# Graph attention over sorted neighbour lists: x carried in the key/value rows, and the weighing of values split between two engines

**Profiler page.** One profiled execution on the slowest core, in us unless ns is written; L12 is line 12 of the kernel. 1 busy time (PEld: TensorE's weight loads), 2 busy tenths in 40 slices (PEclk: granted clock), 3 DMA queues, 4 the chain that ended last, 5 costly groups with the idle time before them and its releaser, 6 DMA issues. The chain is left out here.

```text
span 515.5 us, 5410 instructions
## 1 busy us (share of the span) xinstructions
PE 403.9 (78%) x1568; PEld 233.0 (45%) x1582; DVE 317.4 (62%) x801; ACT 164.6 (32%) x481; POOL 237.3 (46%) x226
## 2 busy tenths in 40 slices
PE   5989999969989998787699229488697792299970
PEld 2334443323334443364457117366475571177660
DVE  1116043251521436777998999698986974999930
ACT  2222222211223320033235103435355361223680
POOL 2000000000056025775068778788787777787320
PEclk9989999988989999799799759979899898679996
DMA  9999999999999999999996503897678784767010
GB/s 294 402 413 403 404 413 410 350 364 409 407 409 355 370 394 412 404 407 407 405 348 216 176 7 96 268 308 229 215 239 273 238 301 168 240 187 251 27 40 14
DMA packets 55119, 150.46 MB, mean 292 GB/s; under 512 B 14942, under 2 KB 20062, under 8 KB 55088
## 3 DMA queue, kind: packets, MB, share of 16 engines
q1 hardware_dynamic: 25376, 69.35, 35.2%
q0 software_dynamic: 20640, 59.90, 34.3%
q10 hardware_dynamic: 9072, 20.84, 10.4%
HBM read 137.64 MB, written 21.25 MB: 308 GB/s over the span
## 5 line engine op out<-in xcount | busy, mean ns | idle before, releaser
L469 POOL DMA_INDIRECT arena<-kv_table,near x114 | 126.2, 1107 | 61.2 <-issue 33.2
L545 PE MATMUL bank<-w,xT 128*128 128x512 f32 x256 | 118.5, 607 | 1.5 <-DMA w<-in_L_gnn_Wks_dram 1.5
L598 PE MATMUL bank<-ident,arena 128*128 128x128 f32 x456 | 65.6, 303 | 59.3 <-DVE arena L1042 59.1
L433 POOL DMA_INDIRECT order_table<-rec,rank x32 | 33.0, 1031 | 150.2 <-DVE rank L948 140.8
L598 PEld LDWEIGHTS bank<-ident,arena 128*128 128x128 f32 x456 | 59.2, 158 | 66.8 <-issue 62.4
L996 DVE TENSOR_TENSOR row<-arena,bank 128x1024 f32<-128x1024 f32 (+5 forms) x34 | 65.8, 1936 | 20.3 <-DMA arena<-kv_table,near 14.7
L521 PE MATMUL bank<-arena,digit 128*128 128x512 bf16 x242 | 65.6, 410 | 12.0 <-DVE arena L861 11.3
L861 DVE TENSOR_TENSOR arena<-arena,ident 128x128 f32<-128x128 f32 x32 | 9.3, 290 | 105.2 <-DMA arena<-in_adj_dram 105.2
L583 PE MATMUL bank<-w,xT 128*128 128x512 f32 x128 | 67.2, 651 | 5.5 <-DVE lg L1027 4.5
L545 PEld LDWEIGHTS bank<-w,xT 128*128 128x128 f32 x256 | 47.9, 197 | 50.3 <-issue 49.8
L1042 DVE TENSOR_TENSOR arena<-arena,pr 128x1536 f32<-128x1536 f32 (+2 forms) x48 | 67.0, 1424 | 1.1
(11 more groups left out here) (87 smaller groups left out, 338.7 us busy)
## 6 DMA issues: line engine op xcount, KB each, us to landing
arena<-in_adj_dram SPq DMA_DIRECT2D x128, 512.0 KB, 18.9
kv_table<-row ACTq DMA_DIRECT2D x32, 512.0 KB, 7.5
row_x<-in_x_dram ACTq DMA_DIRECT2D x31, 128.0 KB, 7.0
arena<-kv_table,near POOLq DMA_INDIRECT x114, 5.5
w<-in_L_gnn_Wks_dram SPq DMA_DIRECT2D x2, 256.0 KB, 4.1
w<-in_L_gnn_Wvs_dram SPq DMA_DIRECT2D x2, 256.0 KB, 5.0
w<-in_L_gnn_Wqs_dram SPq DMA_DIRECT2D x2, 256.0 KB, 17.7
wo_sb<-in_L_gnn_Wo_dram SPq DMA_DIRECT2D x1, 512.0 KB, 7.4
```

The lines of the kernel that those rows point to most:

```text
L433: nc.gpsimd.indirect_dma_start(order[:, :], bass.IndirectOffsetOnAxis(ap=rank[:, i:i + 1], axis=0), rec[:, i, :], None).then_inc(order_out ...
L469: nc.gpsimd.indirect_dma_start(gathered(t)[:, a, :], None, kv[:, :], bass.IndirectOffsetOnAxis(ap=near[:, place, 1 + a:2 + a], axis=0), bo ...
L545: last = nc.tensor.matmul(banks[KV + 2 * (n % 2) + j][:], xT[:, n % 2, c, :], w[:, c, j * HK:(j + 1) * HK], start=(c == 0), stop=(c == DC ...
L598: last = nc.tensor.matmul(banks[OT_PS[t % 2]][:, k * P:(k + 1) * P], v[:, a, HK + k * P:HK + (k + 1) * P], ident[:], start=(a == 0 and k = ...
```

**Old kernel.**

- time, median of 3: 517.09 us (516.56 to 519.72)
- profiled execution: its time, its span: 517.27 us, 515.5 us
- TensorE busy: 403.9 us (78%)
- VectorE busy: 317.4 us (62%)
- ScalarE busy: 164.6 us (32%)
- GpSimd busy: 237.3 us (46%)
- moved by DMA: 150.46 MB, mean 292 GB/s

**Reference program.**

```python
adj = jnp.maximum(adj, jnp.eye(n))
keys    = jnp.einsum('nj,hjk->hnk', x, Wks)       # x: 4096 x 256, Wks: 8 x 256 x 64
queries = jnp.einsum('nj,hjk->hnk', x, Wqs)
values  = jnp.einsum('nj,hjk->hnk', x, Wvs)
atts = jnp.einsum('hqk,hmk->hqm', queries, keys) / 64 ** 0.5
atts = softmax(atts - 1e16 * (1 - adj), axis=-1)
y = jnp.einsum('hqm,hmk,hko->qo', atts, values, Wo)
out = layernorm(x + y)
```

**Patch.**

- Rows of the table: for the first 2048 nodes 4 KB (key, value) as before; for the other 2048 nodes 5 KB (x, key, value). Four DRAM-to-DRAM copies on GpSimd's queue put x into the wide rows while the tiles are projected.
- A node is no longer marked as its own neighbour in the adjacency; its own row is slot 0, gathered by its own number. In the first 16 tiles x is still gathered by itself (eight tiles of it ahead); in the other 16 one gather brings x, key and value of the node.
- The gather of a tile's own row is issued two tiles ahead (`SELF_AHEAD`), the other slots in their turn. Gathered tiles, projected rows and adjacency buffers share one space, laid out anew.
- In tiles of three slots or more ScalarE multiplies some slots by their weights, head by head (64 columns at a time): 3 of 12, 1 of 5, 4 or 3; 24 of 114 in all. VectorE does the rest.
- TensorE's order within a tile: x of the tile after next is turned before `project_sum`, and its query comes after it; the residual is added by transposing the turned x back.

```diff
-    SLOTS = 25
-    MORE = 8
+    SELF_AHEAD = 2
+    SHARE = [c // 4 if c > 3 else c // 3 for c in CAP]
...
+            for c in range(X_COPIES):
+                pool.wait_ge(xT_ps, 5 * c + 1)
+                part = slice(c * HALF // X_COPIES, (c + 1) * HALF // X_COPIES)
+                nc.gpsimd.dma_start(wide[part, 0:D], x[HALF:, :][part, :]).then_inc(x_copied, 16)
...
+            def fetch_self(t):
+                own_kv = bass.IndirectOffsetOnAxis(ap=rec[:, ORDER[t], 0:1], axis=0)
+                own = bass.IndirectOffsetOnAxis(ap=own_row[:, ORDER[t], 0:1], axis=0)
+                pool.wait_ge(near_ok, 4 * (t // GT) + 4)
                 pool.wait_ge(adj_used, SCANNED[t])
+                if max(ROOM[t][1], t - RING + 1) > 0:
+                    pool.wait_ge(pv_ps, max(ROOM[t][1], t - RING + 1))
+                if X_FIRST <= t < GT:
+                    fetch_x(t)
+                if t < GT:
+                    nc.gpsimd.indirect_dma_start(gathered(t)[:, 0, :], None, kvx[:, :], own_kv).then_inc(self_in[t % RING], 16)
+                else:
+                    nc.gpsimd.indirect_dma_start(with_x(t), None, kvx[:, :], own).then_inc(self_in[t % RING], 16)
...
             for t in range(T + LAG):
+                if t + SELF_AHEAD < T and not GT - SELF_AHEAD <= t < GT:
+                    fetch_self(t + SELF_AHEAD)
                 if t < T:
-                    fetch(t)
-                while asked <= ahead(t):
-                    fetch_x(asked)
-                    asked += 1
+                    fetch_others(t)
...
+            def weigh(t):                       # ScalarE
+                v = gathered(t)
+                act.wait_ge(probs, t + 1)
+                for a in range(CAP[t] - SHARE[t], CAP[t]):
+                    for h in range(H):
+                        part = v[:, a, HK + h * KD:HK + (h + 1) * KD]
+                        last = nc.scalar.activation(part, part, ACT.Copy, scale=pr[:, t % SIDES, a, h:h + 1])
+                    last.then_inc(weighted_act, 1)
...
             for v in range(T + 2):              # ScalarE
                 if v < T:
                     weights(v)
+                if 1 <= v <= T:
+                    weigh(v - 1)
                 if v >= 2:
                     join(v - 2)
...
             for v in range(T + 1):              # TensorE
                 if v:
                     accumulate(v - 1)
+                if v + 2 < T:
+                    turned(v + 2)
                 if late_tile(v) is not None:
                     pack(late_tile(v))
+                if v:
+                    project_sum(v - 1)
                 if v + 2 < T:
                     query(v + 2)
-                if v + 3 < T:
-                    turned(v + 3)
-                if v:
-                    project_sum(v - 1)
```

More of the change, by code:

```diff
@@ L44, in graph_attention_resnorm_kernel @@
     LIMITS = [(0, 1, 12), (1, 3, 5), (3, 6, 4), (6, 10, 3), (10, 15, 2), (15, 16, 1)]
+    WIDE = 2 * HK + D
     ORDER = [15, 12, 7, 13, 3, 10, 2, 9, 11, 0, 14, 5, 4, 8, 1, 6] + [GT + i for i in (2, 11, 12, 8, 4, 3, 10, 13, 1, 0, 5, 6, 14, 9, 7, 15)]
@@ L52, in graph_attention_resnorm_kernel, with scanned_from @@
     BUFFERS = 8
+    BUFFER = [(t - 2) % BUFFERS if t < FIRST_LATE else BUFFERS - 2 + t % 2 for t in range(T)]
     PARTS = 4
-    BUFFER = [t % BUFFERS if t < FIRST_LATE else t % 2 for t in range(T)]
     USES = [BUFFER[:t + 1].count(BUFFER[t]) for t in range(T)]
     LAST_USE = [max([e for e in range(t) if BUFFER[e] == BUFFER[t]], default=-1) for t in range(T)]
-    SLOTS = 25
-    MORE = 8
+    PIECE = 6
+    UNITS = 159
+    POOL = UNITS * D
+    SLOT_UNITS = 2 * HK // D
+    FIRST_UNIT = PIECE * HK // D
+    ADJ_0 = POOL - BUFFERS * N
+    EARLY_UNITS = UNITS - 2 * N // D
     MORE_FROM = 12
-    PER = N // (2 * HK)
+    X_FIRST = 8
+    X_COPIES = 4
+    SELF_AHEAD = 2
+    ROW_UNITS = 4 * SLOT_UNITS
     def rooms():
-        user = [-1] * (SLOTS + MORE)
+        user = [-1] * UNITS
+        for i in range(X_FIRST // 2):
+            user[ROW_UNITS + i] = X_FIRST // 2 + i
         plan = []
         for t, c in enumerate(CAP):
[L69 to L72, removed]
+            size = 1 + c * SLOT_UNITS
+            n = UNITS if t >= MORE_FROM else EARLY_UNITS
+            a = min(range(FIRST_UNIT, n - size + 1), key=lambda a: (max(user[a:a + size]), a))
+            plan.append((a, max(user[a:a + size]) + 1))
+            user[a:a + size] = [t] * size
         return plan
     ROOM = rooms()
[L77 to L83, removed]
+    assert all(ROOM[t][1] <= max(t - 2, 0) for t in range(T))
+    def scanned_from(a, b):
+        return max([t for t in range(T) if a * D < ADJ_0 + (BUFFER[t] + 1) * N and b * D > ADJ_0 + BUFFER[t] * N], default=-1) + 1
+    SCANNED = [scanned_from(ROOM[t][0], ROOM[t][0] + 1 + CAP[t] * SLOT_UNITS) for t in range(T)]
     WEIGHED = 3
+    SHARE = [c // 4 if c > 3 else c // 3 for c in CAP]
     BATCH = 4
@@ L100, in graph_attention_resnorm_kernel @@
     HALF = N // 2
-    kv = nc.dram_tensor("kv_table", (N, 2 * HK), fp32, kind="Internal").ap()
+    PIECES = HALF * SLOT_UNITS + HALF * (SLOT_UNITS + 1)
+    kvx = nc.dram_tensor("kvx_table", (PIECES, D), fp32, kind="Internal").ap()
     order = nc.dram_tensor("order_table", (N, 1 + NEAR), i32, kind="Internal").ap()
@@ L115, in graph_attention_resnorm_kernel @@
         ident = sb("ident", [P, P])
+        others = sb("others", [P, P])
         digit = sb("digit", [P, DIGITS, P], bf16)
@@ L124, in graph_attention_resnorm_kernel @@
         nodes = sb("nodes", [P, T], i32)
-        w = sb("w", [P, DC, 3 * HK])
+        w = sb("w", [P, DC, HK])
         wo_sb = sb("wo_sb", [P, HC, D])
         eps = sb("eps", [P, 1])
[L129 to L132, removed]
+        space = sb("space", [P, POOL])
+        xT = sb("xT", [P, SIDES, DC, P])
         keys = sb("keys", [P, BATCH, SEGS * 8], i32)
@@ L151, in graph_attention_resnorm_kernel @@
         near = sb("near", [P, T, 1 + NEAR], i32)
-        mask = sb("mask", [P, T, NEAR])
+        mask = sb("mask", [P, T, 1 + NEAR])
         crowd = sb("crowd", [P, 2 * len(BATCHES)])
@@ L156, in graph_attention_resnorm_kernel @@
         flag = sb("flag", [P, 1], i32)
-        spent = row[:].rearrange("p b c -> p (b c)")
-        prod = spent[:, 0:PIECE * HK].rearrange("p (a c) -> p a c", c=HK)
-        later_x = spent[:, (SIDES - 1) * 2 * HK:].rearrange("p (u d) -> p u d", d=D)
+        prod = space[:, 0:PIECE * HK].rearrange("p (a c) -> p a c", c=HK)
+        row = space[:, 0:SIDES * 2 * HK].rearrange("p (b c) -> p b c", c=2 * HK)
+        row_x = space[:, SIDES * 2 * HK:SIDES * WIDE].rearrange("p (b d) -> p b d", d=D)
+        w_kv = space[:, SIDES * WIDE:SIDES * WIDE + DC * 2 * HK].rearrange("p (c k) -> p c k", c=DC)
+        assert SIDES * WIDE + DC * 2 * HK <= ADJ_0
         lg = sb("lg", [P, SIDES, CAPS[0], H])
@@ L166, in graph_attention_resnorm_kernel @@
         oT_sb = sb("oT_sb", [P, HC, P])
+        own_row = sb("own_row", [P, T, 1], i32)
         joined_sb = sb("joined_sb", [P, RESULTS, D])
@@ L174, in graph_attention_resnorm_kernel @@
         shift = sb("shift", [P, SIDES, 1])
[L176 to L179, removed]
+        logits = space[:, POOL - 2 * N:POOL - N]
+        kT = space[0:KD, POOL - N:POOL]
+        spare = space[:, 0:POOL - 2 * N]
         taken = [0]
@@ L214, in graph_attention_resnorm_kernel @@
         wk_in = sem("wk_in")
+        x_copied = sem("x_copied")
+        x_alone = [sem(f"x_alone{i}") for i in range(RING)]
         wv_in = sem("wv_in")
@@ L227, in graph_attention_resnorm_kernel @@
         ident_ok = sem("ident_ok")
+        others_ok = sem("others_ok")
         before_zero = sem("before_zero")
@@ L249, in graph_attention_resnorm_kernel @@
         weighted = sem("weighted")
+        weighted_act = sem("weighted_act")
         oT_copied = sem("oT_copied")
@@ L278, in graph_attention_resnorm_kernel @@
         kv_in = [sem(f"kv_in{i}") for i in range(RING)]
-        xq_in = [sem(f"xq_in{i}") for i in range(RING)]
+        self_in = [sem(f"self_in{i}") for i in range(RING)]
         given = [sem(f"given{i}") for i in range(RESULTS)]
@@ L322, in graph_attention_resnorm_kernel, with with_x @@
         adj_v = adj.rearrange("(t p) (h m) -> t h p m", p=P, h=2)
-        kv_v = kv.rearrange("(t p) c -> t p c", p=P)
+        bare = kvx[0:HALF * SLOT_UNITS, :].rearrange("(n a) d -> n (a d)", a=SLOT_UNITS)
+        wide = kvx[HALF * SLOT_UNITS:, :].rearrange("(n a) d -> n (a d)", a=SLOT_UNITS + 1)
+        kv_halves = (bare, wide[:, D:])
+        kv_tiles = [half.rearrange("(t p) c -> t p c", p=P) for half in kv_halves]
         order_g = order.rearrange("(g i p) c -> g p i c", i=GT, p=P)
-        kv_h = kv.rearrange("(t p) (g k) -> p t g k", p=P, k=KD)
-        kv_b = kv.rearrange("(b t p) (g k) -> b p t g k", p=P, t=4, k=KD)
+        kv_h = [half.rearrange("(t p) (g k) -> p t g k", p=P, k=KD) for half in kv_halves]
```

(130 more changed lines are left out.)

16 lines of the change are left out of this document (7 added, 9 removed).

**Effect.** The kernel now needs 5.2% more time.

| | before | after |
|---|---|---|
| time, median | 517.49 us (516.56 to 519.72) | 544.28 us (544.19 to 544.61) |
| ratio | | 1.052, 95% interval 1.0484 to 1.0557 |
| span of the profiled execution | 515.5 us | 542.4 us |
| VectorE, ScalarE, GpSimd busy | 317.4, 164.6, 237.3 us | 306.2, 208.7, 213.3 us |

The account below looks back on a forecast made before the run. DMA was taken to bound the kernel to about 260 us, then GpSimd's issuing and VectorE almost equally to about 475 us. Forecast: 517 - 13 (gathers) - 14 (weighing) + 5 (copies) + 8 (ScalarE) = 503 us, range 487 to 519 us.

Parts of the forecast that it names:

- The sum: Whole kernel: 517 us before, less 13 for gathers and 14 for weighing, plus 5 for copies and 8 for ScalarE: 503 us.
- instructions times 1.4 us: GpSimd, second half: a gather costs 1.107 us and about 0.29 us of issue; 16 fewer gathers remove 22 us.
- The gathers of x, 13 us back: Second half: 16 gathers fewer give back at most VectorE's idle 9.9 and 16.3 us; half counted, 13 us.
- VectorE's weighing, 14 us off: VectorE weighs 114 slots in 67.0 us, 0.588 us each; 24 slots fewer take 14 us off its path.
- 8 us for ScalarE: In tiles of three or four slots ScalarE's turn, with the wait for TensorE's transposes, comes near VectorE's: 8 us added.
- The net of 6 us: Weighing of slots: 14 us taken off VectorE's path, against 8 us added for ScalarE's turn.
- The rival named as the strongest: ScalarE's weighing chains 20 tiles, about 2 us more each; copy delays first gathers 8 us: about 525 us; slower by over 1%: 0.15.
- The price of one ScalarE operation: ScalarE's 192 operations of 64 columns: about 0.35 us each, from 295 and 601 ns for 1 and 256 columns; 67 us in all.
- The copies, 5 us: Copying 2.1 MB of x into the wide rows while DMA is full adds about 5 us at 406 GB/s.
- the 14 us forecast: Whole kernel: the gain forecast for the change, from 517 us to 503 us.

**Why the prediction was wrong.**

**Main cause.** The change asks for a tile's own row two tiles ahead, and GpSimd issues in order. Where the room of that later tile is still in use, GpSimd stands still, and the other rows of the current tile, whose rooms are free, and the second sort stand behind it. GpSimd waited 68.2 us for rooms where it had waited 18.4, 37.6 us of it in one wait, ahead of the tile with 12 slots. With the lookahead set from two tiles to none, and all else of the change kept, the kernel took 511.05 us instead of 544.28. With the lookahead out and only its waits left in their places it took 539.21 us, so waits without early gathers cost 28 us; about half of these went by another way than in the change (15.3 us of waiting for the counts of the second sort).

The waits of VectorE say how. Against the version without lookahead it waited 27.0 instead of 0.4 us for gathered rows and 17.1 instead of 7.6 us for the second lists, 36 us more in the two, and the spans differ by 33.1 us.

**The sum, 517 - 13 - 14 + 5 + 8 = 503 us.** The prediction held that GpSimd's issuing and VectorE's work bound the second part almost equally and that the change relieves both. The step that failed is that the sum has no term for the lookahead: it was put at nothing without a reason, and it cost 33 us. The prediction took GpSimd for a rate (instructions times 1.4 us), where it is also a queue. The group of its gathers had 61.2 us of idle time in front of it and only 33.2 us of that were issue; the other 28 were waits, 9.2 us of them before the first gather and 17.82 us for the room of tile 9, the one with 12 slots. The diff moved a gather with such a wait in front of gathers that had none. That could have been read from the plan of rooms and the order of the loop; the wait in the timeline of before gives a first price, though it grew to 37.6 us.

**The gathers of x, 13 us back.** The wait was seen rightly: VectorE's wait for gathered rows, all of it in the second 16 tiles, fell from 14.7 to 0.4 us without the lookahead. What it gave was less, for part of it turned into a wait for TensorE's query. With neither lookahead nor ScalarE's share the kernel was only 0.5% faster than before, about 3 us, and the copies alone cost 5; if the two add, some 8 us are left for the merged gathers and all else, an estimate, since no run has these gathers alone. With the lookahead nothing of it is seen.

**VectorE's weighing, 14 us off, and 8 us for ScalarE.** The work was right: 67.0 to 53.6 us. The net of 6 us was about right too: with all 114 slots back on VectorE the kernel took 549.50 us with the lookahead and 517.20 us without it, 4 to 5 us more each time by the ratios to the kernel before. But that was partly luck, for the reason given was not the one found. TensorE's sums waited only 1.4 us in all for ScalarE's slots in the changed kernel. Without the lookahead VectorE waited 10.8 us for TensorE's query, where it waits 4.7 us when it weighs all slots itself (9.2 and 4.1 us with the lookahead): 5 to 6 us of the saving turn into a wait. VectorE arrives before the query, and TensorE has no time to spare there: around 467 us of that version it goes from one tile's sum to the next, 6.13 us, with 0.24 us of idle time. The rival named as the strongest, that ScalarE's weighing becomes the chain, was wrong: taking it away made the kernel slower. Its 525 us does not follow from its own terms either: 2 us in each of 20 tiles in place of the 8, and 8 us for the copies in place of the 5, make 517 - 13 - 14 + 8 + 40 = 538 us.

**The price of one ScalarE operation.** Estimated at 0.35 us, 2.8 us a slot and 67 us in all; measured 333 ns for one, 2.02 us for a slot of eight, and 47.8 us in all:

```profile
262.35 2.02 ACT L807 ACTIVATE space<-space,pr 128x64 f32<-128x64 f32 x8
```

The eight overlap: (2.02 - 0.333) / 7 gives one every 0.24 us. The Trainium skill ("ScalarE: Activation LUTs", section "What ACT_TABLE_LOAD costs") gives 186 ns and 0.833 ns a column, about 93 ns more for each operand read from a pointer, and an overlap of about 93 ns between neighbours. Worked out from these figures, that is an estimate of 332 ns for 64 columns with one pointer, and of one every 239 ns. The trace agrees with both (333 ns and 0.24 us).

**The copies, 5 us.** Right: put alone into the kernel before, they cost 0.97% (0.62 to 1.32%), about 5 us, while the DMA share was 1.03 until the adjacency had come in. The Trainium skill ("Trainium Kernel Development and Optimization", section "Key Constraints") says that transfers issued from the queues of SyncE, ScalarE and GpSimd all run on the same 16 DMA engines and interleave; the trace agrees, since the copies on GpSimd's queue moved VectorE's first tile by 5.65 us, while adjacency came in on SyncE's.

Without the lookahead the main waits and the work nearly add up to the gain: 8.6 us later at the first tile, 14.3 us less waiting for rows, 13.3 us less weighing (67.0 to 53.7 us), 9.4 us more waiting for the query (1.4 to 10.8 us), 2.6 us more for the second lists (5.0 to 7.6 us): 7.0 us less, where the span is 6.2 us shorter (509.3 against 515.5). Smaller terms (3.9 us of VectorE's idle time gone, 2.7 and 1.6 us come) are left out. So the change without its lookahead gave 1.4%, some 7 us, half of the 14 us forecast.

**What to carry to other kernels.**

An engine that issues gathers in order is a queue. Before a request is moved ahead, ask what it waits for, at which moment that comes free, and what stands behind it meanwhile; a prefetch whose buffer is not yet free holds back work that is ready. The wait by itself need not cost: with one of 26.2 us that had no ready gather behind it, VectorE waited 0.4 us for rows in all. Idle time in front of a group of issues that is not issue time is the price list: moving the request that has it moves the wait onto whatever comes behind. And busy time that falls on the engines that were the bounds (here VectorE and GpSimd), while the whole takes longer, points at the order of the work, not at its amount.

**What was unexpected of the hardware.**

Operations of ScalarE on 64 columns with a scale from memory show 333 ns each, but follow each other every 0.24 us, so that a chain of small ones costs about a quarter less than its durations add up to.
